# Relative-position attention on tiles of 128 tokens: bias read one tile behind its writes, deeper buffers, and new orders on all engines

## What was changed

Nothing of the arithmetic changes but one form: `less_best` becomes a `scalar_tensor_tensor` (subtract the best value, given as a scalar per partition, then multiply by ones). Otherwise:

- SP: `write_rel(c - 1, 1)`, `write_rel(c, 0)`, `keep_row`, `read_rel(c - 1)`: the read of a tile stands behind the first write of the next one.
- `sq` and `scratch` get three buffers, `v` four. `copy_scores(n)` waits for `add_bias(n - 3)` in place of `add_bias(n - 2)` and of the writes of n - 2; `copy_v(n)` waits for `weigh(n - 4)` in place of `weigh(n - 3)`.
- `add_bias` is taken one turn later (`c - 6`), as is what follows it; POOL normalises tile `c - 6` first in its turn.
- `transpose_first` now comes ahead of `transpose_last`.
- All five orders are new. ACT has `copy_v` and the first scores at the front, `exps` behind `select_first`, and the copies of q and k at the end. DVE has `norm_1`, `scale_h`, `norm_2` in the middle of its turn, far from `invert`, which releases POOL's `normalise`.

The core of the diff:

```diff
-        v = sb("l_v", [128, 3, 2, D])
-        sq = sb("l_sq", [128, 2, 2, PR, Q + REL])
+        v = sb("l_v", [128, 4, 2, D])
+        sq = sb("l_sq", [128, 3, 2, PR, Q + REL])
...
                     sp.wait_ge(s_sq, 6 * n + 3 * b + 3)
-                    wait(sp, s_z, n - 1)
+                    wait(sp, s_z, n - 2)
...
-                for c in range(NT + 4):
+                for c in range(NT + 5):
+                    write_rel(c - 1, 1)
                     write_rel(c, 0)
-                    write_rel(c, 1)
-                    read_rel(c)
-                    keep_row(c - 4)
+                    keep_row(c - 5)
+                    read_rel(c - 1)
...
-                for c in range(NT + 7):
-                    weigh(c - 4)
+                for c in range(NT + 6):
+                    project_out(c - 5)
                     score(c - 1, 0)
                     transpose_xn(c)
+                    transpose_first(c - 4)
+                    transpose_t(c - 6)
+                    score(c - 1, 1)
+                    transpose_last(c - 4)
+                    gates(c - 6)
+                    weigh(c - 4)
+                    project_qk(c)
+                    project_v(c)
                     positions(c - 6)
-                    project_out(c - 4)
-                    transpose_t(c - 5)
-                    score(c - 1, 1)
-                    transpose_last(c - 3)
-                    project_qk(c)
-                    transpose_first(c - 3)
-                    gates(c - 5)
-                    project_v(c)
...
-                    if b == 0:
-                        wait(act, s_wr[n % 2], 32 * (n // 2))
-                        wait(act, s_z, n - 1)
+                    if b == 0 and i == 0:
+                        wait(act, s_z, n - 2)
...
-                for c in range(NT + 6):
-                    pad_q(c - 1, 0)
+                for c in range(NT + 7):
+                    scale_row(c - 6)
+                    gate_exp(c - 7)
+                    copy_v(c - 1)
+                    copy_scores(c - 1, 0, 0)
+                    copy_scores(c - 1, 0, 1)
+                    copy_scores(c - 1, 0, 2)
                     copy_pT_first(c - 4)
-                    pad_q(c - 1, 1)
+                    copy_xnT(c)
+                    copy_tT(c - 6)
+                    copy_pT_last(c - 4)
+                    copy_scores(c - 1, 1, 0)
+                    copy_scores(c - 1, 1, 1)
+                    copy_scores(c - 1, 1, 2)
+                    select_first(c - 4)
                     exps(c - 3)
-                    copy_v(c - 1)
-                    select_first(c - 4)
-                    scale_row(c - 5)
-                    copy_scores(c - 1, 0)
-                    copy_xnT(c)
-                    gate_exp(c - 6)
-                    copy_tT(c - 5)
-                    copy_scores(c - 1, 1)
-                    copy_pT_last(c - 3)
                     copy_k(c)
+                    pad_q(c, 1)
+                    pad_q(c, 0)
...
                 for c in range(NT + 10):
-                    meanvar_1(c - 1)
+                    arg_1(c - 1)
+                    add_h(c - 8)
+                    stats_2(c - 8)
+                    places(c - 10)
+                    meanvar_2(c - 8)
+                    norm_1(c - 2)
+                    scale_h(c - 8)
+                    norm_2(c - 9)
+                    arg_2(c - 8)
+                    stats_1(c)
+                    add_bias(c - 6)
+                    row_max(c - 6)
                     best_gates(c - 9)
-                    scale_h(c - 8)
                     which_gates(c - 9)
+                    less_max(c - 6)
                     mark(c - 9)
+                    invert_gates(c - 10)
+                    less_best(c - 9)
                     mask_of(c - 9)
+                    select_heads(c - 7)
                     row_sum(c - 6)
+                    meanvar_1(c)
                     invert(c - 6)
-                    select_heads(c - 7)
-                    less_best(c - 9)
+                    slots(c - 10)
                     spread_places(c - 9)
-                    norm_2(c - 8)
-                    arg_1(c - 1)
...
-                for c in range(NT + 10):
+                for c in range(NT + 11):
+                    normalise(c - 6)
+                    send_row(c - 10, 0)
+                    send_row(c - 11, 3)
+                    add_count(c - 9)
                     power_1(c)
-                    send_row(c - 8, 0)
-                    keep_h(c - 7)
-                    power_2(c - 6)
-                    send_row(c - 8, 1)
-                    send_row(c - 9, 3)
-                    send_row(c - 8, 2)
-                    normalise(c - 4)
-                    weights(c - 7)
-                    add_count(c - 7)
+                    send_row(c - 10, 1)
+                    send_row(c - 10, 2)
+                    power_2(c - 7)
+                    weights(c - 9)
+                    keep_h(c - 8)
```

More of the change, by code:

```diff
@@ L790, in read_rel @@
                     sp.wait_ge(s_wr[n % 2], 32 * (n // 2 + 1))
+                    wait(sp, s_z, n - 1)
                     size = PR * REL
@@ L883, in transpose_first @@
                         return
-                    pe.wait_ge(s_pT2, n + 1)
+                    pe.wait_ge(s_p, n + 1)
+                    wait(pe, s_pT2, n)
                     for j in range(4):
@@ L979, in pad_q @@
                         return
+                    act.wait_ge(s_qk, n + 1)
+                    wait(act, s_s, 6 * (n - 1))
                     nc.scalar.activation(qpad[:, n % 2, :, :, h, :].rearrange("p g b w -> p (g b) w"),
@@ L987, in copy_v, with copy_scores @@
                     act.wait_ge(s_vm, n + 1)
-                    wait(act, s_pv, n - 2)
+                    wait(act, s_pv, n - 3)
                     for b in range(2):
                         part = slice(b * Q, (b + 1) * Q)
-                        nc.scalar.activation(v[part, n % 3, b, :], psA[part, 0:D], ACT.Copy).then_inc(s_v, 1)
-                def copy_scores(n, b):
+                        nc.scalar.activation(v[part, n % 4, b, :], psA[part, 0:D], ACT.Copy).then_inc(s_v, 1)
+                def copy_scores(n, b, i):
                     if not here(n):
                         return
-                    if b == 0:
-                        wait(act, s_wr[n % 2], 32 * (n // 2))
-                        wait(act, s_z, n - 1)
-                    for i in range(PG):
-                        act.wait_ge(s_s, 6 * n + 3 * b + i + 1)
-                        nc.scalar.activation(sq[:, n % 2, b, i::PG, :], psS[i][:, :, :], ACT.Copy).then_inc(s_sq, 1)
+                    if b == 0 and i == 0:
+                        wait(act, s_z, n - 2)
+                    act.wait_ge(s_s, 6 * n + 3 * b + i + 1)
+                    nc.scalar.activation(sq[:, n % 3, b, i::PG, :], psS[i][:, :, :], ACT.Copy).then_inc(s_sq, 1)
                 def exps(n):
@@ L1091, in meanvar_1 @@
                     dve.wait_ge(s_st1, n + 1)
+                    wait(dve, s_xn, n - 1)
                     carry(0)
@@ L1123, in add_bias @@
                     nc.vector.tensor_tensor(z[:, n % 2, :, :, :].rearrange("p j b w -> p b j w"),
-                                            sq[:, n % 2, :, :, 0:Q], bias[:, n % 2, :, :, :], ALU.add).then_inc(s_z, 1)
+                                            sq[:, n % 3, :, :, 0:Q], bias[:, n % 2, :, :, :], ALU.add).then_inc(s_z, 1)
                 def row_max(n):
@@ L1193, in scale_h @@
                         return
+                    dve.wait_ge(s_ag2, n + 1)
                     wait(dve, s_row, n - 1)
```

33 lines of the change are left out of this document (10 added, 23 removed).

## The computation

```python
rel_idx = jnp.clip(pos[:, None] - pos[None, :], -MAX_REL, MAX_REL) + MAX_REL
scores = jnp.einsum('bhqd,bhkd->bhqk', Q, K)
scores = scores + jnp.einsum('bhqd,qkd->bhqk', Q, rel_emb[rel_idx])
attn = jax.nn.softmax(scores * scale, axis=-1)
ctx = jnp.einsum('bhqk,bhkd->bhqd', attn, V)      # then @ Wo + bo, added to h
```

## The kernel as it stood

| | us |
|---|---|
| median of 3 runs | 1489.27 (1486.05 to 1494.25) |
| profiled execution, its own time | 1484.2 |
| its span | 1482.4 |
| mean granted clock of TensorE | 0.879 of full speed |
| first to last start of `add_bias` in stage 2 (32 tiles) | 574.27 to 938.87 |

### One profiled run, no edit

How to read it: one execution, slowest core, us unless ns; L and a number is a source line. 1 busy time by engine, 2 the same in 40 slices (tenths; PEclk the granted TensorE clock), 3 DMA queues, 4 the chain that set the end, 5 groups by cost and what they waited for, 6 DMA issues and landing times. The chain is left out here.

```text
span 1482.4 us, 31739 instructions
## 1 busy us (share of the span) xinstructions
PE 1241.8 (84%) x9134; PEld 1012.6 (68%) x9135; DVE 1047.7 (71%) x3159; ACT 784.4 (53%) x2309; POOL 832.9 (56%) x1115
## 2 busy tenths in 40 slices
PE   6999999999999979898889898516688888888840
PEld 4777777777777857777777787405577677676730
DVE  4777777777777743867787767616777877878849
ACT  3666666666666645755666556205544444444420
POOL 3454445444544441556777667643477777777734
PEclk9999999999999996968878868555699999999975
DMA  3111111011111204545554555215422222222239
GB/s 85 44 30 30 29 44 30 30 30 44 30 29 31 70 6 126 126 97 108 110 117 108 113 113 122 40 25 162 137 84 84 84 83 84 84 85 84 84 106 362
DMA packets 150369, 122.00 MB, mean 82 GB/s; under 512 B 69797, under 2 KB 131847, under 8 KB 149208
## 3 DMA queue, kind: packets, MB, share of 16 engines
q1 hardware_dynamic: 131928, 87.02, 22.2%
q0 software_dynamic: 18320, 33.48, 7.6%
HBM read 73.58 MB, written 47.54 MB: 82 GB/s over the span
## 5 line engine op out<-in xcount | busy, mean ns | idle before, releaser
L1756 POOL DMA_INDIRECT expert_out<-e_y,e_target x144 | 147.1, 1021 | 85.3 <-ACT e_y L1609 59.0
L639 POOL TENSOR_SCALAR p_p<-p_p,p_inv 128x256 f32<-128x256 f32 x384 | 190.6, 515 | 0.0
L1748 POOL DMA_INDIRECT e_row<-token_rows,e_source x144 | 151.6, 1053 | 54.1 <-issue 31.6
L444 ACT ACTIVATE p_p<-p_psS,p_negmax 128x256 f32<-128x256 f32 x384 | 176.4, 477 | 7.1 <-DVE p_negmax L537 5.2
L637 POOL TENSOR_TENSOR p_idle<-p_inv 128x1 f32<-128x1 f32 x64 | 12.4, 194 | 287.1 <-DVE p_inv L545 287.1
L1526 PE MATMUL e_psF<-e_w,e_x_high 128*128 x432 | 144.2, 389 | 28.0 <-DVE e_x_low L1681 20.1
L465 ACT ACTIVATE p_pT<-p_psT 128x512 f32<-128x512 f32 x128 | 77.4, 605 | 168.5 <-PE p_psT L365 168.5
L1594 ACT ACTIVATE e_sig<-e_glu 128x192 f32<-128x192 f32 x144 | 52.4, 364 | 215.4 <-DVE e_glu L1689 215.4
L1363 POOL DMA_INDIRECT slot_table<-l_entry,l_sloti x128 | 140.1, 1095 | 35.5 <-issue 35.5
L537 DVE TENSOR_REDUCE p_negmax<-p_psS 128x2 f32<-128x512 f32 x192 | 123.0, 683 | 39.9 <-PE p_psS L351 39.7
L383 PE MATMUL p_psO<-p_pT,p_v 128*32 128x128 f32 x1536 | 127.6, 276 | 0.1
(11 more groups left out here) (184 smaller groups left out, 3595.1 us busy)
## 6 DMA issues: line engine op xcount, KB each, us to landing
rel_scratch<-l_sq SPq DMA_DIRECT2D x64, 384.0 KB
l_bias<-rel_scratch SPq DMA_DIRECT2D x128, 96.0 KB
c_part<-expert_out SPq DMA_DIRECT2D x8, 1536.0 KB, 17.4
e_w_raw<-in_w SPq DMA_DIRECT2D x16, 576.0 KB, 3.9
p_x<-in_xT SPq DMA_DIRECT2D x32, 256.0 KB, 2.9
p_x<-in_xT SPq DMA_DIRECT2D x64, 128.0 KB, 3.1
token_rows<-l_row SPq DMA_DIRECT2D x32, 96.0 KB
out<-hall SPq DMA_DIRECT2D x8, 384.0 KB, 8.0
```

Of the source, the lines that this page charges most:

```text
L444: last = nc.scalar.activation(p[:, b, j, :], psS[u][:, g, :], ACT.Exp, bias=negmax[:, b, j:j + 1], scale=1.0, accum_out=total[:, b, j:j + 1])
L639: last = nc.gpsimd.tensor_scalar(p[:, b, j, :], p[:, b, j, :], inv[:, b, j:j + 1], 1.0, ALU.mult, ALU.mult)
L1748: nc.gpsimd.indirect_dma_start(x[:, k.ring, :], None, rows[:, :], bass.IndirectOffsetOnAxis(source[:, k.n:k.n + 1], 0))\
L1756: nc.gpsimd.indirect_dma_start(places[:, :], bass.IndirectOffsetOnAxis(target[:, k.n:k.n + 1], 0), y[:, k.ring, :], None).then_inc(s_sent[ ...
```

## Timing with the edit

Faster: a run takes 3.0% less time than it did.

The changed kernel takes 1447.45 us (median of 4 runs, 1434.27 to 1453.67), the kernel before on the same chip 1489.86 us (4 runs, 1486.05 to 1494.25): a ratio of 0.9703, 95% interval 0.9629 to 0.9776. The forecast was 1440 us, and a gain of 48 us where 42 came. The profiled execution took 1445.72 us, its span is 1443.9 us, and its mean granted clock 0.898.

A forecast was written before the change was run, and what follows sets the result against it. Bound: late bias DMA stalling PE and dropping its clock, 11.76 us a tile. DVE 9.5, POOL 9.5, PE 8.2 gave 9.6, plus 0.3 for falls: 9.9. Gain 57.7 less 9.5 filling, net 48: 1440 us, range 1425 to 1455.

The forecast's parts named there:

- PE at the lower clock: PE in stage 2: two or three clock falls at 5 us each, 0.3 us a tile.
- with some 3 us to spare: Bias at `add_bias`: lands 13.7 us behind the copy, due about 17; DVE's wait of 1.46 us a tile goes.
- Rival B: PE's clock goes on falling, the gate closing every third or fourth tile after late `normalise`: pace 11.0, 1475 us, chance 0.2.
- nothing is late by that: SP's queue: `keep_row`, now ahead of `read_rel`, waits for ACT's `scale_row` but delays nothing; no cost.
- The route from a late DVE to PE's clock: Late `add_bias` through `less_max`, `exps`, `copy_v` to PE: goes with PE's stall of 10.1 us in six times.
- `arg_1` held 1.1 us, `less_best` free: DVE beside POOL's `normalise`: `arg_1` is held 1.1 us if POOL starts at once; `less_best`, moved away, costs nothing.
- PE's loop: Chain from one `weigh` to the next through `normalise`, transposes and copies: 8.7 us, perhaps off by a microsecond.
- POOL's turn: POOL: 8.5 us busy plus 1.0 us of issue gaps at indirect DMAs, 9.5 us a tile if waits vanish.
- Rival C: Longer chain inside one PE turn replaces the DMA wait: loop 11, pace about 12.3, slower at 1515 us, chance 0.08.
- A: DVE, POOL and PE mesh well, no held `arg_1`, no clock fall: pace 9.2, 1419 us, chance 0.2.
- D: Bias still late, as reads issued a turn later undo the later use: pace about 11.5, 1487 us, chance 0.05.
- Filling and draining: Ends of stage 2: one more turn of filling costs 9.5 us; draining takes as many turns as before.

The follow-up runs named there:

- the ports: The kernel before with DVE's `less_best` and `norm_2` put ahead of `row_sum`, away from POOL's `normalise`: 1508.74 against 1505.49 us, ratio 1.0038.
- the swap on ACT: The kernel before with ACT's `copy_v(c - 1)` put ahead of `exps(c - 3)`: 1529.89 against 1488.02 us, ratio 1.0294.
- the old bias: The changed kernel with reads taking the bias written two tiles ago, from five scratch slots: 1442.18 against 1506.99 us, ratio 0.9551.

## Looking back

### Why the prediction was right, and which steps missed

The time was right within 7 us, and the direction and the mechanism stand: without the transfer the clock is 1.00 and the pace 9.05 us, and with the reads far enough behind it is 0.99 and 9.22. That the number came so close is in part chance, since terms of the sum were off against each other. A clean tile takes 9.1 us and not 9.6. The wait for the bias, put at nothing, costs 0.83 us a tile. PE at the lower clock costs 0.45 and not 0.3. The pace is 10.4 and not 9.9, 0.5 x 31 = 15 us more; against it the first `add_bias` came 2.5 us later and not 9.5, and draining took 5 us more.

Nor was the bias used a whole turn later. In DVE's order `add_bias` went from the end of one turn to the middle of the next. In the kernel before, the last copy of the tile that is added at 832.53 us is this:

```profile
815.69 1.26 ACT L1001 ACTIVATE l_sq<-l_psS 128x384 f32<-128x384 f32 x3 [0.39 <-PE l_psS L865]
```

It ends at 816.95. The bias was due 13.0 us behind that (832.53 - 2.54 - 816.95) and landed 15.6 us behind it. In the late tile of the changed kernel it was due 15.8 us behind the copy and landed 18.5 us behind it.

- **The bias "with some 3 us to spare": missed.** In the late tile above the reads begin 8.6 us behind the copy and not 7, their issue takes 5.5 us and not 2.6, the landing 4.5 and not 4.1: 18.5 us in place of 13.7. And it was due at 766.92 (769.65 less the 2.73 of waiting), 15.8 us behind the copy and not 17. 3.3 - 4.8 - 1.2 = -2.7 us, the wait in the trace. The use came only 2.8 us later than before, as above, and the reads 2.9 us later. The 1.46 us a tile that were to go came down to 0.83. The clock was to be 0.93 or more, and is 0.91. Rival B had the clock go on falling, as it does, but for 1.4 us a tile and behind a late `normalise`; the falls cost 0.4 to 0.8 us a turn from 650 to 850 us in the two traces, and those of the first stand behind a late bias.
- **SP, "nothing is late by that": missed.** It looked at ACT's `scale_row`, and not at SP's own line. The four reads keep SP busy 2.6 to 5.5 us, and the write of the next tile's second half stands behind them. One place in that line is worth 0.9962 against 0.970, the wait for the landing about 0.013, and reading two tiles behind from the middle of the turn 0.953.
- **"The route from a late DVE to PE's clock" goes: half right.** The stall on `copy_v` went from 10.1 to 1.6 us. But a late `add_bias` also holds up `mask_of`, for which `positions` waits. I had followed the one route that the late tile showed, and not each step behind `add_bias` in the new order.
- **`arg_1` held 1.1 us, `less_best` free: right in size, worth nothing.** In the changed kernel `less_best` has 202 ns at the median and 206 at most, `norm_2` 412 and 417, and `arg_1` a maximum of 1507 ns. Undoing the hold brings nothing, and freeing the two in the kernel before brings nothing: DVE was not the bound, and its time goes into the wait for the bias. The turn of DVE, put at 8.4 to 9.5 us, was no bound of its own either way.
- **PE's loop and POOL's turn: right enough.** Rival C is out: without the transfer PE's turns take 9 us with no fall. A's clean pace of 9.2 is what a clean tile has. POOL stood idle for 2.1 us a tile and not under 1 (159.51 of 200 us busy), since the turns were longer. D, the bias still late, was true in 13 of 22 tiles, only less often than before.
- **Filling and draining: right in sum by chance.** The forecast was 9.5 and 0 us, the trace has 2.5 and 5. Most of the lost filling sits behind the first start and is a part of the pace: the first three turns take 37.1 us (7.95, 16.70 and 12.47) where clean ones take 27.4.

No part of the change gives the gain by itself: the buffers 0.9986, the ports 1.0038, the swap on ACT 1.0294, all without SP's new order 0.9962. It comes from the later use together with an order in which each engine meets work that is ready. Not tried alone was the later use of the bias in the old order of the other engines; how much of the gain is from PE's order, or from ACT's, is open.

### What to carry to other kernels

When a round trip through DRAM is put further ahead, draw the issuing queue as an engine of its own: what each DMA takes to issue, what waits at its head, and which ready transfer stands behind it. Slack must be given there, ahead of the waiting step, and not only where the data is used. And follow the late instruction to TensorE by every step behind it in its engine's order, since one stall of 1.97 us on such a route was followed by the lower clock.

### What the runs showed of the hardware

- The issue of one read of 96 KB kept SP 0.63 us at the median, but up to 3.45 us in the changed kernel, so that four took from 2.6 to 5.5 us. The price of an issue is not fixed; what stretched the long ones no run shows.
- SP's waits for the landing of writes of 384 KB reached 8.2 us in the kernel before (650 to 880 us), 9.7 us with the reads in front.
- A DVE step with one element a row was held for the whole of POOL's `normalise` (1375 ns at the median in place of 208), as the Trainium skill has it (SBUF — State Buffer, section on the two separate sides); the trace agrees, and avoiding it alone gained nothing in either kernel.
- Of a tile's 1280 KB, 1152 go to and from the scratch. The busy share of the DMA engines does not follow the rate: 0.63 at 130 GB/s in the changed kernel and 0.85 at 133 with the old bias (650 to 880 us), 0.99 at 144 with the reads two tiles behind and `keep_h` on DVE. Nor does a high share show that transfers bind: at 1.06 no engine waited for one.
- A stall of PE of 1.97 us, with PE busy 0.58 of 2 us, was followed by clock 0.50, and a turn with PE busy throughout at 0.50 took 13.53 us where 9.1 is clean.
